# Substitution ahead of the convolution taps, and its blocks through 64x64 images in memory

## The edit

The blocks travel as parts of 64x64 images. Two transfers take both diagonal 64x64 parts of every LT matrix into memory, four load the 16x16 blocks from there; after the substitution four transfers write the blocks into a second image, which a transfer fills with zeros once at the start, and two bring whole 64x64 parts into TB, so that GpSimd's zeroing of TB is gone. In the program of each engine the fourth products (TensorE) and their weights (VectorE) stand ahead of the state update and the output rows, and on VectorE the substitution stands ahead of all convolution taps, in pieces around the second chunk's carry and scale. Names of semaphores and counts follow; a count of 16 belongs to one transfer.

```diff
-NBLK = P // BLK
+PER = D // BLK
...
-        blocks_L, blocks_T = k.blocks
+        image_L, image_T = k.images
...
@@ -1290,39 +1290,43 @@
                 def send_blocks(n, par):
 
                     if n > 0:
-                        sp.wait_ge(small_L_loaded, n * 16)
+                        sp.wait_ge(small_L_loaded, n * PER * 16)
                     sp.wait_ge(LT_done, (n + 1) * NG * B)
-                    for blk in range(NBLK):
-                        rows = slice(blk * BLK, (blk + 1) * BLK)
-                        sp.dma_start(blocks_L[blk].rearrange("x j i -> j x i"),
-                                     LT[rows, par, :, :, rows].rearrange("p q b t -> p (q b) t"))\
-                            .then_inc(blocks_out, 16)
-                    sp.wait_ge(blocks_out, (n + 1) * NBLK * 16)
+                    for h, half in enumerate(HALVES):
+                        sp.dma_start(image_L[h].rearrange("x j i -> j x i"),
+                                     LT[half, par, :, :, half].rearrange("p q b t -> p (q b) t"))\
+                            .then_inc(image_L_out, 16)
+                    sp.wait_ge(image_L_out, (n + 1) * 2 * 16)
                     if n > 0:
                         sp.wait_ge(small_done, n * SMALL_STEPS)
-                    sp.dma_start(small_L[:, :, :], blocks_L.rearrange("k x j i -> (k x) j i"))\
-                        .then_inc(small_L_loaded, 16)
+                    for blk in range(PER):
+                        rows, part = slice(blk * BLK, (blk + 1) * BLK), slice(32 * blk, 32 * (blk + 1))
+                        sp.dma_start(small_L[part, :, :], image_L[:, :, rows, rows].rearrange("h x j i -> (h x) j i"))\
+                            .then_inc(small_L_loaded, 16)
 
                 def fetch_blocks(n):
 
                     sp.wait_ge(small_done, (n + 1) * SMALL_STEPS)
                     if n > 0:
-                        sp.wait_ge(TB_loaded, n * NBLK * 16)
+                        sp.wait_ge(TB_loaded, n * 2 * 16)
+                    for blk in range(PER):
+                        rows, part = slice(blk * BLK, (blk + 1) * BLK), slice(32 * blk, 32 * (blk + 1))
+                        sp.dma_start(image_T[:, :, rows, rows].rearrange("h x j i -> (h x) j i"), small_T[part, :, :])\
+                            .then_inc(small_T_out, 16)
+                    sp.wait_ge(small_T_out, (n + 1) * PER * 16)
+                    if n > 0:
                         sp.wait_ge(TT_done, ((n - 1) * NL + 1) * NG)
-                    sp.dma_start(blocks_T.rearrange("k x j i -> (k x) j i"), small_T[:, :, :])\
-                        .then_inc(small_T_out, 16)
-                    sp.wait_ge(small_T_out, (n + 1) * 16)
-                    for blk in range(NBLK):
-                        rows = slice(blk * BLK, (blk + 1) * BLK)
-                        c0 = blk * BLK % D
-                        sp.dma_start(TB[rows, :, :, c0:c0 + BLK].rearrange("p q b t -> p (q b) t"),
-                                     blocks_T[blk].rearrange("x j i -> j x i")).then_inc(TB_loaded, 16)
-
+                    for h, half in enumerate(HALVES):
+                        sp.dma_start(TB[half, :, :, :].rearrange("p q b t -> p (q b) t"),
+                                     image_T[h].rearrange("x j i -> j x i")).then_inc(TB_loaded, 16)
+
+                sp.dma_start(image_T.rearrange("h x j i -> (h x j i)").rearrange("(p n) -> p n", p=P),
+                             I_["zeros"][:, 0:2 * NG * B * D * D // P]).then_inc(image_zero, 16)
                 load_pair(0, 0)
                 load_pair(1, 1)
                 sp.dma_start(w_out[:, :].unsqueeze(1), wo_src(0)).then_inc(wo_loaded, 16)
                 send_blocks(0, 0)
-                sp.wait_ge(blocks_zero, 1)
+                sp.wait_ge(image_zero, 16)
                 fetch_blocks(0)
                 for p in range(NP):
                     n = p + 1
@@ -1415,7 +1419,7 @@
                 def turn(p, lv, q):
 
                     if lv == 0:
-                        pe.wait_ge(TB_loaded, (p + 1) * NBLK * 16)
+                        pe.wait_ge(TB_loaded, (p + 1) * 2 * 16)
                         if p > 0:
                             pe.wait_ge(o_tok_done, (p - 1) * NG + q + 1)
                     else:
@@ -1551,10 +1555,10 @@
                     for hd in range(2):
                         solve_last(p, hd)
                     next_products(2)
+                    next_products(3)
                     update_state(p, par)
                     for hd in range(2):
                         out_rows(p, par, hd)
-                    next_products(3)
                     read_state(p, par)
                     run_ahead(0, 1)
                     for hd in range(2):
@@ -1833,9 +1837,9 @@
 
                 def small_start(n):
 
-                    dve.wait_ge(small_L_loaded, (n + 1) * 16)
+                    dve.wait_ge(small_L_loaded, (n + 1) * PER * 16)
                     if n > 0:
-                        dve.wait_ge(small_T_out, n * 16)
+                        dve.wait_ge(small_T_out, n * PER * 16)
                     nc.vector.tensor_copy(small_T[:, :, :], small_eye[:, :, :]).then_inc(small_done, 1)
 
                 def small_rows(n, first, stop):
@@ -1921,11 +1925,11 @@
                     for hd in range(2):
                         scale_u(p, par, hd, 0)
                     next_weigh(2)
+                    next_weigh(3)
                     for hd in range(2):
                         dve.wait_ge(o_in_psum, p * NG + hd + 1)
                         nc.vector.tensor_copy(o_tok[:, 0:NT:2, heads[hd]], G[hd][:, :, 0:D])\
                             .then_inc(o_tok_done, 1)
-                    next_weigh(3)
                     for hd in range(2):
                         dve.wait_ge(seen_in_psum, p * 2 + hd + 1)
                         dec = bc(grow[:, bass.ds(2 * p + hd, 1), 1:NT:2].rearrange("p o n -> p (o n)"), 2, 2 * D)
@@ -1934,27 +1938,26 @@
                         dve.wait_ge(seen_done, p * 2 + hd + 1)
                         nc.vector.tensor_tensor(resid[:, hd], v_tok[:, par, 1:NT:2, heads[hd]],
                                                 seen[:, hd, :, 0, :], ALU.subtract).then_inc(resid_done, 1)
-                    convolve(0, 1)
+                    if n < NP:
+                        small_start(n)
+                        small_rows(n, 15, 12)
                     for hd in range(2):
                         less_carry(p, 2 + hd, resid[HIGH, hd])
-                    convolve(0, 2)
                     if n < NP:
-                        small_start(n)
-                        small_rows(n, 15, 10)
+                        small_rows(n, 12, 7)
                     for hd in range(2):
                         scale_u(p, par, hd, 1)
                     if n < NP:
-                        small_rows(n, 10, 5)
-                    convolve(0, 3)
-                    convolve(1, 1)
+                        small_rows(n, 7, 0)
+                    convolve(0, 1, 2)
                     for hd in range(2):
                         dve.wait_ge(o_in_psum, p * NG + 2 + hd + 1)
                         nc.vector.tensor_tensor(o_tok[:, 1:NT:2, heads[hd]], G[2 + hd][:, :, 0:D],
                                                 seen[:, hd, :, 1, :], ALU.add).then_inc(o_tok_done, 1)
-                    if n < NP:
-                        small_rows(n, 5, 0)
+                    convolve(0, 3)
+                    convolve(1, 1)
+                    sum_out(p)
                     convolve(1, 2, 3)
-                    sum_out(p)
                     convolve(2, 1, 2, 3)
 
                 def gate_out(p, par):
@@ -2059,7 +2062,6 @@
                         key_length(n, m)
 
                 pool.memset(pad[:, :, :, :], 0.0).then_inc(pads_zero, 1)
-                pool.memset(TB[:, :, :, :], 0.0).then_inc(blocks_zero, 1)
                 for q in range(NG):
                     make_g_tri(0, q)
                 lengths(0, 0)
@@ -2080,7 +2082,7 @@
     k.nc = nc
     k.bufs = [nc.dram_tensor(f"slot_rows{run}", [E * CAP, H], F32).ap() for run in range(2)]
     results = [nc.dram_tensor(f"slot_results{run}", [E * CAP, H], F32).ap() for run in range(2)]
-    k.blocks = [nc.dram_tensor(f"small_blocks{i}", [NBLK, NG * B, BLK, BLK], F32).ap() for i in range(2)]
+    k.images = [nc.dram_tensor(f"image{i}", [2, NG * B, D, D], F32).ap() for i in range(2)]
     with ExitStack() as ctx:
         def sb(name, shape):
             return ctx.enter_context(nc.sbuf_tensor(name, shape, F32))
```

More of the change, by code:

```diff
@@ L1232, in stage_delta @@
         AT_done = sem("AT_done")
-        blocks_zero = sem("blocks_zero")
-        blocks_out = sem("blocks_out")
+        image_zero = sem("image_zero")
+        image_L_out = sem("image_L_out")
         small_L_loaded = sem("small_L_loaded")
```

## What the kernel has to compute

```python
mixed = lax.conv_general_dilated(mixed, conv_w, (1,), [(K_CONV - 1, 0)], ..., feature_group_count=CONV_DIM)  # 4 taps
...
def step(Sstate, xs):
    q_t, k_t, v_t, g_t, b_t = xs
    Sstate = Sstate * jnp.exp(g_t)[..., None, None]
    kv = jnp.einsum('bhk,bhkv->bhv', k_t, Sstate)
    delta = (v_t - kv) * b_t[..., None]
    Sstate = Sstate + k_t[..., :, None] * delta[..., None, :]
    o_t = jnp.einsum('bhk,bhkv->bhv', q_t, Sstate)
    return (Sstate, o_t)
```

## Baseline

| what | before |
|---|---|
| time, median of 3 executions (lowest to highest) | 1669.64 us (1669.49 to 1670.65) |
| the profiled execution's own time | 1662.67 us |
| its span in the profile | 1660.7 us |
| mean granted TensorE clock | 0.911 |
| TensorE matmuls busy | 1315.0 us (79%) |
| VectorE busy | 998.8 us (60%) |
| ScalarE busy | 476.0 us (29%) |
| GpSimd busy | 400.3 us (24%) |

### One profiled run, no edit

The page is one execution under the profiler, slowest core; times in us unless marked ns, Lnnn a source line. Parts: engine busy times, 40 slices in busy tenths (PEclk is TensorE's granted clock), DMA queues, the critical chain, the costliest instruction groups (busy, mean ns, idle before and its releaser), DMA issues. The chain is left out here.

```text
span 1660.7 us, 31792 instructions
## 1 busy us (share of the span) xinstructions
PE 1315.0 (79%) x12724; PEld 953.2 (57%) x12724; DVE 998.8 (60%) x2529; ACT 476.0 (29%) x1041; POOL 400.3 (24%) x350
## 2 busy tenths in 40 slices
PE   2888858856879897888978889788897987885685
PEld 1555544533657566576665666656666665674452
DVE  2888851245775767757677576775767767643222
ACT  0444431222332322323223232332323323112120
POOL 1000003034124122241322413224132241211304
PEclk9999978977899899998999899998998999985798
DMA  5000023610100100001010010100101001002272
GB/s 171 1 1 1 1 80 120 192 54 29 27 14 18 30 8 24 13 19 30 8 24 12 19 30 8 24 11 20 30 8 24 9 23 17 8 11 59 93 220 89
DMA packets 105260, 65.56 MB, mean 39 GB/s; under 512 B 75493, under 2 KB 92924, under 8 KB 105056
## 3 DMA queue, kind: packets, MB, share of 16 engines
q1 hardware_dynamic: 102048, 55.49, 12.7%
q0 software_dynamic: 3072, 8.11, 1.6%
HBM read 50.22 MB, written 17.83 MB: 41 GB/s over the span
## 5 line engine op out<-in xcount | busy, mean ns | idle before, releaser
L1352 PE MATMUL psum<-d_xT,d_w_pair 128*128 128x512 f32 x384 | 183.8, 618 | 4.8 <-DMA d_w_pair<-in_d_w_pair 4.7
L1762 DVE SCALAR_TENSOR_TENSOR d_conv_qk<-d_pad,d_w_pair,d_conv_qk 128x1024 f32<-128x1024 f32 x96 | 121.7, 1282 | 71.3 <-ACT d_conv_qk L1660 70.1
L1426 PE MATMUL psum<-d_ident,d_TB 64*64 64x64 f32 x1024 | 57.3, 307 | 123.5 <-DMA d_TB<-small_blocks 123.5
L2037 POOL TENSOR_TENSOR d_o_sum_e<-d_o_sum,d_q_floor 128x16 f32<-128x16 f32 x16 | 17.1, 1066 | 488.4 <-DVE d_o_sum L1831 488.4
L1426 PEld LDWEIGHTS psum<-d_ident,d_TB 64*64 64x64 f32 x1024 | 54.6, 218 | 126.5 <-DMA d_TB<-small_blocks 126.5
L1808 DVE SCALAR_TENSOR_TENSOR d_LT<-psum,d_k_weight,d_decay 128x128 f32<-128x128 f32 x256 | 72.0, 344 | 80.1 <-PE psum L1411 79.5
L2032 POOL TENSOR_TENSOR d_decay_incl<-d_decay,tri_incl 128x512 f32<-128x512 f32 x64 | 79.0, 1263 | 166.6 <-ACT d_decay L1667 166.6
L1352 PEld LDWEIGHTS psum<-d_xT,d_w_pair 128*128 128x128 f32 x384 | 69.6, 193 | 76.2 <-issue 67.0
L1636 ACT COPY d_pad<-psum 128x512 f32<-128x512 f32 x96 | 56.4, 587 | 194.5 <-PE psum L1352 194.5
L1854 DVE TENSOR_TENSOR d_joined<-psum,d_off_mask 128x256 f32<-128x256 f32 x128 | 54.2, 424 | 95.7 <-PE psum L1435 94.1
L1671 ACT COPY d_TN<-psum 128x256 f32<-128x256 f32 x128 | 47.7, 372 | 178.9 <-PE psum L1426 174.2
(11 more groups left out here) (211 smaller groups left out, 2827.2 us busy)
## 6 DMA issues: line engine op xcount, KB each, us to landing
m_w_gu<-in_m_w_gu SPq DMA_DIRECT2D x32, 352.0 KB, 5.2
d_w_pair<-in_d_w_pair SPq DMA_DIRECT2D x16, 518.0 KB, 3.6
m_w_d<-in_m_w_d SPq DMA_DIRECT2D x32, 176.0 KB
m_rows<-slot_rows SPq DMA_DIRECT2D x32, 128.0 KB, 3.0
slot_results<-m_res SPq DMA_DIRECT2D x32, 128.0 KB, 5.5
d_w_out<-in_d_w_out SPq DMA_DIRECT2D x16, 128.0 KB, 2.2
small_blocks<-d_LT SPq DMA_DIRECT2D x128, 16.0 KB, 1.7
d_small_L<-small_blocks SPq DMA_DIRECT2D x16, 128.0 KB, 2.0
```

What stands on the lines that cost most here:

```text
L1352: last = pe.matmul(PS[:, m % 4, :], w_pair[:, par, w0:w0 + P], xT[:, c, half * 512:(half + 1) * 512], start=(c == 0), stop=(c == KC - 1))
L1426: last = pe.matmul(C[q][half, b, :], inv[half, q, b, :], ident2[half, :], start=True, stop=True)
L1762: nc.vector.scalar_tensor_tensor(out=conv_of(par, j), in0=pad[:, j, :, tap:tap + T], scalar=w_pair[:, par, w0:w0 + 1], in1=conv_of(par, j) ...
```

## Expected

The prediction took the chain from LT to TB as TensorE's main wait and VectorE as the new limit once shortened. About 4.2 us over 14 pairs (59 us), plus 2 for the last, less 1 or 2 for zeroing, gave 1611 us, range 1596 to 1638.

## On the chip

Faster: a run takes 2.5% less time than it did.

The changed kernel takes 1626.28 us (median of 4 executions, 1622.89 to 1631.79) against 1669.57 us before; the ratio is 0.9751 with a 95% interval of 0.9712 to 0.9789. The profiled execution took 1622.89 us, with a span of 1621.1 us (1660.7 before). The mean granted TensorE clock is 0.919 (0.911 before).

The account below looks back on a forecast made before the run.

Parts of the forecast that it names:

- LT is complete about 2 us earlier: Delta stage, each pair: last products and weights move ahead of the state work, so LT is complete at 816.3, not 818.4.
- The substitution starts in what had been idle time of VectorE and ends earlier: VectorE, each pair: data at 824, in its 3.94 us idle time at 825.11; substitution ends near 834, not 839.5.
- Twelve transfers make the round trip out and in 7.5 us and the fetch 7 us: Sync engine's trips: at about 0.47 us an issue, LT's blocks reach VectorE in about 7.5 us, the result TB in 7.
- TB is there near 841, and TensorE's wait falls from 7.9 to 2 or 3 us: Ahead of the inversion, each pair: TB arrives at 841, where its first matmul started at 846.44; wait falls from 7.86 us.
- VectorE is the new limit, with 4.2 us a pair left of the gain: Later taps end near 848, masks and key lengths run back to back; about 4.2 us a pair, 59 us over 14 pairs.
- The last pair adds 2 us: End of the delta stage: the last pair adds 2 us to the 59 us gained over 14 pairs with taps.
- The zeroing at the front costs 1 or 2 us: Front of the kernel: the transfer that zeroes the image costs 1 or 2 us once.
- Small pieces on both sides double each trip to 14 us, the substitution holds the carry, and the kernel is slower: Strongest way to a slower kernel: 64-byte pieces, trips of some 14 us, TensorE's carry held, about 1695 us; chance slower 0.07.

## Looking back

### Why the prediction was right about the gain and wrong about its size

The main cause of the measured outcome: in each pair of heads TensorE waits for TB, the inverted 16x16 blocks, at the end of a chain that runs from LT, the matrices to be inverted, out to memory, back to VectorE's substitution, out again and into TB. The new order of the instructions shortens this chain, and TensorE's wait over the 14 pairs from the second to the fifteenth fell from 110.9 to 70.6 us. With the new order and the old 18 transfers the kernel took 1579.9 us against 1669.7 us, a gain of 90 us; with the new transfers and the old order it took 1707.7 us, 38 us more. The whole change, 1626.3 us, is the gain of the order less 46 us that the new transfers take back. The forecast was 1611 us, within 1596 to 1638: a gain of 59 us, where 43 us were measured.

- *LT is complete about 2 us earlier.* Right. From a pair's first matmul on TB to the next pair's first send, the transfer that takes LT's blocks to memory, it took 39.0 us, 41.4 before; with only the fourth products and weights put back to their old place it took 41.4 us again, and the kernel 1659.4 us, 33 us or 2.2 us a pair more.
- *The substitution starts in what had been idle time of VectorE and ends earlier.* Right. It took 9.0 us to the first store, where it took 11.1 us broken by two taps, and it no longer waits behind two others.
- *Twelve transfers make the round trip out and in 7.5 us and the fetch 7 us.* This step failed. I had reckoned that an issue costs about 0.47 us whatever it moves and that fewer issues make up for more pieces. The medians are 8.7 us (first send to the substitution's start) and 8.9 us (first store to first matmul), together 3 us more. The two sends took as long as the eight, 5.0 us to the load's issue; they move 256 KB each and land after 4.2 us, where the small ones landed after 1.7 us. The load and the store, one transfer each before, became four in a row: cutting only these two into four, with the old layout and the new order, cost 30 us, from 1579.9 to 1610.4 us, and the times from the first load's issue to the substitution and from the first store to the first fetch grew by 1.06 and 1.13 us. The rest came with smaller pieces and a larger fetch: another 0.4 and 0.5 us on these two times and 0.3 us on the fetch, 1.2 us a pair where that kernel and the whole change differ by 16 us in all. No run tells the two apart.
- *TB is there near 841, and TensorE's wait falls from 7.9 to 2 or 3 us.* The wait fell by half of that: it was 5.0 us a pair on average over the 14 pairs, and 85.3 us in all.
- *VectorE is the new limit, with 4.2 us a pair left of the gain.* This step failed. VectorE's last tap does end as late as forecast, 31.0 us after the first send in one pair (31.7 forecast), but TensorE waited for no mask in any of the 14 pairs. Even with the old transfers, where TB comes earliest, TensorE waited 3.7 us for masks in all 14 pairs and 36.6 us for TB. So the shorter wait was kept whole, and a wait for the scaled rows u, 0.6 us a pair, went besides, for which the forecast had no term. A pair gave 3.4 us on average (47.8 us over 14, not 59). That the time lies within the range is partly luck: the trips were put 3 us a pair too short, while a loss of some 1 us behind VectorE that didn't come about and the gain of 0.6 us made up for part of it.
- *The last pair adds 2 us.* Wrong in its sign: it has no taps to hide the trips behind or to wait for, and lost 3.7 us, of which 3.0 us lie between its first send and its first matmul on TB (23.8 before, 26.8 after).
- *The zeroing at the front costs 1 or 2 us.* Near: TensorE's wait for the first weights is 2.5 us longer. It was 7.1 to 7.2 us in all three kernels with the zeroing transfer and 4.7 us in the three without it.
- *Small pieces on both sides double each trip to 14 us, the substitution holds the carry, and the kernel is slower.* Not borne out: against the same order with the old transfers the trips grew by 1.2 and 1.8 us, and TensorE's wait for VectorE's part of the carry was 4.1 us over the 14 pairs, 3.9 before. But the direction was that of the measured loss, with the old order the new transfers did make the kernel slower than before, and with the fourth products at their old place that wait was 15.3 us.

TensorE's clock, for which the forecast had no term, has a part in what the order alone gained. In the 4 us from the first matmul on TB the mean granted clock was 0.55 of the full 2.4 GHz before and 0.56 in the whole change, so near the lower level of 1.2 GHz, after waits for TB of 7.9 and 5.0 us on average. With the new order and the old transfers, after waits of 2.6 us, it was 0.77, and in six of the 14 pairs it stayed at the full level. The first matmuls on TB took 262 ns there, 307 before and 305 in the whole change, and TensorE's busy time over the pairs was 816.9 us, 826.5 and 827.5. So some 10 of the 88 us that these pairs gained with the order alone are the clock, and none of the 47.8 us of the whole change.

The Trainium skill, "DMA: Bandwidth & Descriptors", section "Rules for kernel authors", says that two transfers to disjoint halves of the partitions serialize and that one transfer over 128 partitions is to be used. Taken over to quarters, by that rule four transfers of 32 partitions can't be quicker than one, and the runs agree: 3.08 us against 2.02 us for the load, with the same bytes in the same pieces.

The Trainium skill, "DMA: Bandwidth & Descriptors", section "Anatomy of one DMA — SWDGE (gpsimd) path", gives a fit for transfers that GpSimd issues, 2.0 us plus the bytes at 436 GB/s; for 256 KB an estimate by it is 2.6 us. The sync engine's transfers of 256 KB in pieces of 256 bytes landed after 4.2 to 4.4 us here, and the measurement decides.

What stays open: why the shares of issue, number of pieces and bytes are as they are within the 256 KB transfers; sends of the same number of bytes in fewer pieces were not tried.

### What to carry to other kernels

Count a trip through memory along its serial legs, not by the number of transfers: a leg ends when its last transfer has landed, so four transfers that stand between two waits cost more than the one they replace (here 30 us in all), even if eight others become two somewhere else. When a change moves work earlier and also changes a transfer, run the two halves apart; here the new order was worth twice the measured gain, 90 us, and the new transfers took half of that back, 46 us. That an engine works without a gap does not make it the limit: with the new order and the old transfers VectorE's masks ran back to back, while TensorE waited ten times as long for TB as for them (36.6 and 3.7 us over 14 pairs). A pair or stage without the usual filler work (here the last one, without taps) shows the bare length of a chain and is a good place to measure it.

### What was not expected of the hardware

Two transfers of 1024 pieces of 256 bytes (512 KB in all) and eight of 256 pieces of 64 bytes (128 KB) took the same 5.0 us from first issue to the next step. An issue by the sync engine was not of one price: 0.34 us alone for 128 pieces of 1 KB, 0.43 to 0.48 us in a row of four or eight, 0.66 us for 1024 pieces. And the time that splitting a 128 KB load into four added, 1.06 us, goes with the longer row of issues (1.70 us in place of 0.34), since the parts themselves land only 0.2 us sooner (1.8 against 2.0 us).
